# Two subtractions of the message layer's attribute split on GpSimd in place of VectorE

**Profiler page.** One profiled execution on the slowest core, in us unless ns is written; L12 is line 12 of the kernel. 1 busy time (PEld: TensorE's weight loads), 2 busy tenths in 40 slices (PEclk: granted clock), 3 DMA queues, 4 the chain that ended last, 5 costly groups with the idle time before them and its releaser, 6 DMA issues. The chain is left out here.

```text
span 3873.5 us, 62556 instructions
## 1 busy us (share of the span) xinstructions
PE 2909.5 (75%) x11557; PEld 1920.9 (50%) x11603; DVE 2986.0 (77%) x6089; ACT 2099.4 (54%) x4716; POOL 2135.7 (55%) x2219
## 2 busy tenths in 40 slices
PE   4788865555577777777764777774389999999798
PEld 3677743333345555556543445442135555555556
DVE  8999855555465999999886788787669999999545
ACT  2799933333323556656314667662227777777321
POOL 2777757777756666666405777771015555555100
PEclk9999977777788999999886887787699999999899
DMA  4003023333424666666514445453236666666501
GB/s 144 7 13 45 23 81 102 105 102 103 100 64 156 198 193 196 195 191 198 119 45 118 125 128 130 124 131 32 79 114 187 185 185 185 185 187 185 140 0 33
DMA packets 286537, 468.38 MB, mean 121 GB/s; under 512 B 103465, under 2 KB 191887, under 8 KB 286329
## 3 DMA queue, kind: packets, MB, share of 16 engines
q0 software_dynamic: 127360, 355.00, 32.5%
q1 hardware_dynamic: 141637, 88.68, 8.9%
q10 hardware_dynamic: 17470, 23.95, 1.8%
HBM read 425.87 MB, written 41.87 MB: 121 GB/s over the span
## 5 line engine op out<-in xcount | busy, mean ns | idle before, releaser
L2083 POOL DMA_INDIRECT x_nodes<-dst_table,m_idx x440 | 424.7, 965 | 540.0 <-ACT m_idx L2091 243.9
L1321 POOL DMA_INDIRECT l_gathered<-value_key_table,l_idx x448 | 450.0, 1004 | 231.8 <-issue 130.8
L1321 POOL DMA_INDIRECT l_gathered<-xl_table,l_idx x448 | 425.3, 949 | 266.1 <-issue 130.7
L1799 PE MATMUL l_ps_sums<-l_values,l_is_lane 128*128 128x257 f32 x880 | 326.2, 534 | 247.4 <-ACT l_values L1775 247.2
L1187 POOL DMA_INDIRECT l_gathered<-h_table,l_idx x440 | 417.2, 948 | 166.8 <-issue 112.3
L2187 PE MATMUL m_ps_sums<-x_nodes 128*128 128x512 f32 x880 | 451.7, 595 | 6.2 <-ACT x_nodes L2114 3.2
L1460 PE MATMUL l_ps_sums<-l_values,l_is_lane 128*128 128x272 f32 x896 | 343.6, 521 | 126.8 <-DVE sums L1595 60.2
L2174 PE MATMUL m_ps_hidden<-src_parts,m_lane_is 128*128 x880 | 428.2, 568 | 1.4 <-ACT m_attr_turned L2120 1.4
L554 PE MATMUL ps_place<-place_chunks,place_lanes 128*128 128x440 f32 x1664 | 366.6, 376 | 68.1 <-ACT place_chunks L523 40.3
L1595 DVE TENSOR_TENSOR sums<-sums,l_ps_sums 128x264 f32 (+1 forms) x896 | 376.5, 420 | 48.6 <-PE l_ps_sums L1460 17.9
L1460 PE MATMUL l_ps_sums<-x_nodes 128*128 128x264 f32 x896 | 281.5, 429 | 155.3 <-DVE sums L1595 76.0
(11 more groups left out here) (347 smaller groups left out, 6077.2 us busy)
## 6 DMA issues: line engine op xcount, KB each, us to landing
l_lane_row<-lane_rows_a SPq DMA_DIRECT2D x224, 128.0 KB, 3.6
m_lane_row<-lane_rows SPq DMA_DIRECT2D x88, 160.0 KB, 3.5
l_gathered<-value_key_table,l_idx POOLq DMA_INDIRECT x448, 3.9
l_gathered<-xl_table,l_idx POOLq DMA_INDIRECT x448
l_gathered<-h_table,l_idx POOLq DMA_INDIRECT x440
x_nodes<-dst_table,m_idx POOLq DMA_INDIRECT x440, 3.7
x_table<-x_nodes ACTq DMA_DIRECT2D x2, 3328.0 KB, 12.8
value_key_table<-p_slots SPq DMA_DIRECT2D x26, 256.0 KB, 2.0
```

Of the source, the lines that this page charges most:

```text
L1321: pool.indirect_dma_start(gathered[:, c, j, :], None, table, bass.IndirectOffsetOnAxis(idx[:, c, j:j + 1], 0))\
L1799: nc.tensor.matmul(ps_sums[:, G * u + j, 0:width], is_lane[:, u, j, :], values[:, u, j, :], start=True, stop=True).then_inc(s_sums, 1)
L2083: pool.indirect_dma_start(gathered[:, c, :], None, table, bass.IndirectOffsetOnAxis(idx[:, u, j:j + 1], 0))\
```

**Old kernel.**

| what | value |
|---|---|
| time, median of 3 runs (range) | 3884.77 us (3881.16 to 3886.47) |
| the profiled execution's time; its span | 3875.28 us; 3873.5 us |
| busy: PE, DVE, ACT, POOL | 2909.5, 2986.0, 2099.4, 2135.7 us |
| message stage, first to last gather | 2882.9 to 3603.1 us |
| first subtraction, DVE 128x80 f32, mean | 234 ns |
| third part, DVE 128x160 bf16<-f32, mean | 318 ns |
| gathers of the stage (x440), mean of one | 965 ns |

**Computes.**

```python
node_i = node_features[i_idx]
node_j = node_features[j_idx]
msg_input = jnp.concatenate([node_i, node_j, edge_features], axis=-1)
h = jax.nn.relu(msg_input @ mW1 + mb1)
messages = h @ mW2 + mb2
aggregated = jax.ops.segment_sum(messages, i_idx, num_segments=...)
```

**Change tried.** The function that makes what is left of the attributes and the one that makes the third part move from the VectorE block to the GpSimd block. VectorE made both for the group two ahead of the one that it adds, after its third and fifth chunk. GpSimd makes the first ahead of its group's gathers, and the third part between its second and third gather. Operands, buffers and semaphores are the same.

```diff
@@ -2071,11 +2071,25 @@
 
             @block.gpsimd
             def _(pool):
+                def first_left(g, u):
+                    pool.wait_ge(s_first, g + 1)
+                    nc.gpsimd.tensor_tensor(left[:, u, :, :], raw[:, u, :, :], attr[:, u, :, 0, :],
+                                            ALU.subtract).then_inc(s_left, 1)
+
+                def third_part(g, u):
+                    pool.wait_ge(s_second, g + 1)
+                    to, shape = pieces(u, 2)
+                    nc.gpsimd.tensor_tensor(to, left[:, u, :, :].unsqueeze(2).to_broadcast(shape),
+                                            attr[:, u, :, 3:4, :].to_broadcast(shape), ALU.subtract).then_inc(s_attr, 1)
+
                 def groups(i, first):
                     for u in range(2):
+                        first_left(2 * i + u, u)
                         pool.wait_ge(s_idx, 2 * i + u + 1)
                         pool.sem_inc(s_go, 1)
                         for j in range(g5):
+                            if j == 2:
+                                third_part(2 * i + u, u)
                             c = u * g5 + j
                             if not first:
                                 pool.wait_ge(s_ps_sums, ring * i + c - ring + 1)
@@ -2219,17 +2233,6 @@
                     nc.vector.tensor_scalar(lane_is[:, u, :, :].rearrange("p j e -> p (j e)"), lane_row[:, u, :],
                                             k.own_lane[:, 0:1], None, ALU.is_equal).then_inc(s_lane_is, 1)
 
-                def first_left(g, u):
-                    dve.wait_ge(s_first, g + 1)
-                    nc.vector.tensor_tensor(left[:, u, :, :], raw[:, u, :, :], attr[:, u, :, 0, :],
-                                            ALU.subtract).then_inc(s_left, 1)
-
-                def third_part(g, u):
-                    dve.wait_ge(s_second, g + 1)
-                    to, shape = pieces(u, 2)
-                    nc.vector.tensor_tensor(to, left[:, u, :, :].unsqueeze(2).to_broadcast(shape),
-                                            attr[:, u, :, 3:4, :].to_broadcast(shape), ALU.subtract).then_inc(s_attr, 1)
-
                 def add(c, m, tile, begin):
                     dve.wait_ge(s_ps_sums, c + 1)
                     if not begin:
@@ -2240,9 +2243,6 @@
                 def groups(i, first, last):
                     if first:
                         lanes(0, 0, 1, 0)
-                        for u in range(2):
-                            first_left(u, u)
-                            third_part(u, u)
                         nc.vector.memset(sums[:, 0:T // 2, :], 0.0).then_inc(s_zero, 1)
                         dve.wait_ge(s_zero, 2)
                     for u in range(GROUPS):
@@ -2262,10 +2262,6 @@
                                 add(c - 4, (m - 4) % TURN, tiles[m % 4], first and m == 4)
                             if j == 1 and not (last and u == GROUPS - 1):
                                 lanes(g + 1, 1 - v, GROUPS // 2 * i + passed + 1 + v, u + 1 if first else 2)
-                            if j == 2 and not (last and u >= GROUPS - 2):
-                                first_left(g + 2, v)
-                            if j == 4 and not (last and u >= GROUPS - 2):
-                                third_part(g + 2, v)
                 rounds_ahead(dve, groups_n // GROUPS, groups)
                 tiles = tile_registers(nc, mybir.EngineType.DVE, k.tile_ib, NC - 4, 4)
                 for m in range(TURN - 4, TURN):
```

**Estimate beforehand.** TensorE bounds the message stage before; after, a 10.2 us loop of waits replaces 8.13 us a group: 2.0 us over some 87 groups is 177 us, plus some 15 for the clock; 3885 + 190 = 4075 us, range 4005 to 4165.

**Effect.** The edit cost 4.4% of the run time.

| what | before | after |
|---|---|---|
| time, median (range), 4 runs each | 3883.75 us (3881.16 to 3886.47) | 4055.81 us (4055.07 to 4058.42) |
| ratio after/before (95% interval) | | 1.044 (1.0426 to 1.0454) |
| the profiled execution's time; its span | 3875.28; 3873.5 us | 4055.54; 4053.5 us |
| message stage, first to last gather | 2882.9 to 3603.1 us | 2893.9 to 3779.3 us |

The kernel is slower by 172.06 us. In the two profiles the stretch from the first to the last gather of the message stage grew from 720.2 to 885.4 us, by 165.2 us: the loss lies in the stage that the change touches. The stage also begins 11 us later in the profile after, but the code ahead of it is the same, and the profiled execution before was itself 8.5 us under the median of the timed runs.

The account below looks back on a forecast made before the run.

Parts of the forecast that it names:

- TensorE sets the pace of the stage: Message stage: TensorE is busy 647.26 of 650.00 us at full granted clock, so it bounds the stage.
- VectorE's relief: Message stage: the two subtractions VectorE gives up, 0.234 and 0.318 us per group, buy next to nothing.
- two rings close: Each message-stage group closes two loops of waits, 9.6 us via the first subtraction and 10.2 us via the transpose; the longer wins.
- the longer ring: Per group: transpose to next index copy's end 6.09, start 0.97, two gathers 2.4, third part 0.5, handovers 0.2: 10.2 us.
- the shorter ring: Through first subtraction: gathers 6.06, third part 0.5, subtraction 0.3, second part to index copy's end 1.73, start 0.97: 9.6 us.
- TensorE idle a fifth of the time: Message stage: with groups 2.0 us longer, TensorE would be idle a fifth of the time.
- the clock step: Message stage: TensorE's idle time may lower its granted clock from 1.00, adding some 15 us.
- GpSimd's durations: On GpSimd, estimated from its own 128x128 select of 0.283 us: first subtraction 0.3 us, third part 0.5 us.

**Why the prediction was right.**

The main cause of the measured outcome (4055.81 us in place of 3883.75, 172 us more) is a ring of waits of 10.11 us per group, on average over the stage, in place of the 8.19 us that TensorE's own work took: third part on GpSimd, transpose on TensorE, products, sums and relus up to ScalarE's index copy for the next group, that group's first and second gather on GpSimd, and then its third part. With the same subtractions still on GpSimd but made one group earlier, the kernel took 3890.56 us, 0.14% over the kernel before.

- The prediction said that TensorE sets the pace of the stage and that VectorE's relief buys nothing. Right: with both subtractions off VectorE and the ring open, the kernel was still 5 us slower than before, and the stage as long as before (713.1 us from the first transpose to the last, beside 712.4). VectorE did not gain all that was taken from it either: its one-hot comparison took 871 ns in place of 547 in the stage.
- It said that two rings close and the longer counts. Right. The third part alone on GpSimd cost 168 us, the first subtraction alone 47 us, both together 172 us.
- It put the longer ring at 10.2 us. The terms, predicted and measured: transpose to index copy 6.09 and 6.23, start of the first gather 0.97 and 0.98, two gathers 2.4 and 2.22, third part 0.5 and 0.64, handover 0.2 and 0.05. The sum of the measured ones is 10.12 us; less 8.13, times 87, it gives 173 us, beside a predicted 177. Both come from single groups, and that they agree so closely is in part luck: most groups took 9.97 us, five took 11.5 to 14.7, and the average over the stage gives 1.93 us a group, 168 us.
- It put the shorter ring at 9.6 us, of which 0.5 us were the third part. With only the first subtraction on GpSimd it measured 8.64 us where those terms without the third part give 9.1. The mis-sized term is ScalarE's stretch from the second part to the index copy: 1.30 us, not 1.73, as the 1.73 us of the kernel before held a wait of ScalarE for VectorE of 0.35 us. This ring isn't the one that sets the time, so the total did not suffer.
- It expected TensorE idle a fifth of the time and added 15 us for a lower granted clock in the stage; no row gave the size of that term. TensorE was idle 17% of the time (busy 663.21 of 800.00 us), and the clock step missed: the granted clock was 1.00 from 2950 to 3750 us, with TensorE idle for some 1.67 us ahead of the transposes. It fell only where the pause was longer, as once in this stretch: 3.45 us, and 0.64 over the next 4.4 us. The 15 us explain most of the difference between 4075 us predicted and 4056 measured. The effect is large where every pause is long: with the third part behind the fourth gather TensorE idled 4.12 us, the clock over the next 3.8 us was 0.58, and the kernel took 4414.54 us, where without a slower clock 4275 were expected.
- GpSimd's durations were estimated at 0.3 and 0.5 us from another operation and measured 0.349 and 0.620 us, against 0.234 and 0.318 on VectorE: 1.5 and 1.9 times as long. Where VectorE's comparison did not run into it, the third part took 0.498 us, 1.6 times as long. The Trainium skill, "GPSIMD Engine Reference", section 4.1, puts two-input elementwise work on GpSimd at about twice VectorE's time; the trace shows less, 1.5 and 1.6 times, and 1.9 only beside the comparison. The third part's length is a term of the ring: 0.30 us more than on VectorE, 87 times, is an estimated 26 of the 172 us. But it is the place in the order that makes this length count: with the same lengths one group ahead, 5 us were left.

**What to carry to other kernels.**

Idle time on an engine is not room for a result that others wait for: GpSimd had 2.07 us idle in each group and needed less than 1 us, and the kernel still lost 172 us, because an engine that works in order makes the result wait behind everything that stands ahead of it. Before moving an operation, walk from it through its consumers back to whatever releases the instruction that will stand ahead of it; if that closes a ring, add up its terms and compare the sum with the period of now. If the ring is longer, make the operation for a later round instead: with one group of lead 5 of the 172 us were left here.

**What the runs showed of the hardware.**

- GpSimd's subtractions took longer where VectorE's one-hot comparison (128x640, bf16 in) ran into them: the first 463 ns with both made one group ahead, in place of 349, and the third part 620 ns in the changed kernel, in place of 498 with the third part behind the fourth gather. The comparison took 547 ns in the kernel before, 548 ns with only the first subtraction moved, and 882 and 871 ns in the changed kernel and the one with a group of lead, where a subtraction followed directly on the gather beside which it ran. What held the comparison up is open: by the records the subtraction began some 0.6 us after it, when a comparison of 547 ns would have ended, and with the third part behind the fourth gather some comparisons took 0.75 us beside gathers alone. The Trainium skill, "GPSIMD Engine Reference", section 1, says that the SBUF interfaces are shared with VectorE and that there is contention with VectorE's instructions in a 2-port perf mode or with two SBUF inputs. The comparison reads one tensor, so by that rule it contends if it ran in such a mode; which mode it used no run here shows, and the trace agrees in so far as the two engines' instructions took longer where they met.
- A group's first gather began 0.97 to 0.98 us after the end of the index copy that released it, in the groups shown, where one gather followed another at 0.30 us. Whoever puts a released gather into a ring pays that start once per turn.
- A pause of 4.12 us between matmuls was followed by 3.8 us at a granted clock of 0.58, a mix of the two levels of 1.2 and 2.4 GHz near the lower (the first 1.9 us were at 0.50, the lower level). One of 3.45 us, in the changed kernel, was followed by 4.4 us at 0.64. Pauses of 1.67 us left it at 1.00.
